# FP4 weights of layer 0 unpacked from byte planes, with sign-extending conversions on ScalarE and one VectorE bit operation

### Which function is being tuned?

```python
NVFP4_LUT = [0.0, 0.5, 1.0, 1.5, 2.0, 3.0, 4.0, 6.0, 0.0, -0.5, -1.0, -1.5, -2.0, -3.0, -4.0, -6.0]

def dequant_nvfp4(W_packed, scales, block=32):   # W_packed: int32 [N, K//2]
    low = W_packed & 15
    high = W_packed >> 4 & 15
    vals = NVFP4_LUT[jnp.stack([low, high], axis=-1).reshape(N, -1)]
    return (vals.reshape(N, K // block, block) * scales[:, :, None]).reshape(N, K)

gate = xt @ Wg.T;  up = xt @ Wu.T                # Wg, Wu: 2048 x 256
inter = gelu(gate) * up
out = inter @ Wd.T                               # Wd: 256 x 2048
...
x = x + s * silu(out)
```

### What was edited?

The codes come as byte planes (uint8) prepared from the int32's bytes by layout alone, one load of 256 KB for each matrix in place of two of 512 KB, all three issued near the start. ScalarE makes three passes for a unit in place of one: byte times 16 into 16 bits; the byte read as int8 into int16 (high nibble, sign-extended); the low byte of the first result read as int8 into int16 (low nibble, sign-extended). VectorE then makes one operation, a shift left by 5 and a mask, in place of four mask-and-shift operations and an OR. In the steps, ScalarE's unit work moves from ahead of the probabilities' upper part to behind it.

```diff
+CODE_BITS = 0x8E00
-        self.codes = [sb(f"codes{m}", [P, MLP], I32) for m in range(3)]
+        self.codes = [sb(f"codes{m}", [P, MLP], U8) for m in range(3)]
-        self.packed = sb("packed", [P, 2, HALF0], U16)
-        self.code, self.sign = sb("code", [P, 2, HALF0], U16), sb("sign", [P, 2, HALF0], U16)
+        self.shifted = sb("shifted", [P, HALF0], U16)
+        self.spread = sb("spread", [P, 2, 2, HALF0], U16)
+        self.code = sb("code", [P, 2, HALF0], U16)
...
-                def load_codes(u):
-                    m, half = UNITS[u]
-                    cols = slice(half * HALF0, (half + 1) * HALF0)
-                    if u >= LOADS:
-                        sp.wait_ge(codes_loaded[u % LOADS], 16 * (u // LOADS))
-                    sp.dma_start(fp4.codes[m][:, cols], A[f"codes{m}"][:, cols]).then_inc(codes_loaded[u % LOADS], 16)
+                def load_codes(m):
+                    sp.dma_start(fp4.codes[m][:, :], A[f"codes{m}"][0]).then_inc(codes_loaded[m], 16)
...
                 load_codes(0)
                 sp.dma_start(qst[:, :, 2 * D:3 * D], w0[:, :, 2 * D:3 * D]).then_inc(vo_loaded, 16)
+                for m in (1, 2):
+                    load_codes(m)
...
-                load_codes(1)
                 spread_scales(1)
-                load_codes(2)
...
                 for u in range(3, len(UNITS)):
-                    load_codes(u)
                     spread_scales(u)
...
-                def unit_pack(u):
+                def unit_high_nibble(u):
                     m, half = UNITS[u]
-                    act.wait_ge(codes_loaded[u % LOADS], 16 * (u // LOADS + 1))
+                    byte = fp4.codes[m][:, half * HALF0:(half + 1) * HALF0]
+                    act.wait_ge(codes_loaded[m], 16)
+                    if u:
+                        act.wait_ge(spread_done, 3 * u)
+                    act.activation(fp4.shifted[:, :], byte, ACT.Copy, scale=16.0).then_inc(spread_done, 1)
                     if u >= 2:
                         act.wait_ge(code_ready, u - 1)
-                    act.activation(fp4.packed[:, u % 2, :],
-                                   fp4.codes[m][:, half * HALF0:(half + 1) * HALF0].bitcast(U8)[:, 0:4 * HALF0:4],
-                                   ACT.Copy).then_inc(pack_done, 1)
+                    act.activation(fp4.spread[:, u % 2, 1, :].bitcast(I16), byte.bitcast(I8), ACT.Copy).then_inc(spread_done, 1)
+                def unit_low_nibble(u):
+                    act.wait_ge(spread_done, 3 * u + 1)
+                    act.activation(fp4.spread[:, u % 2, 0, :].bitcast(I16),
+                                   fp4.shifted[:, :].bitcast(I8)[:, 0:2 * HALF0:2], ACT.Copy).then_inc(spread_done, 1)
...
                 ln.copy_out(act, 0)
-                unit_pack(0)
+                unit_high_nibble(0)
                 act.wait_ge(vo_loaded, 16)
                 act.activation(wqkv[:, 0, :, 2 * D:3 * D], qst[:, :, 2 * D:3 * D], ACT.Copy).then_inc(qkvo_hi, 1)
+                unit_low_nibble(0)
...
                 projected_hi(3)
-                unit_pack(1)
+                unit_high_nibble(1)
+                unit_low_nibble(1)
                 projected_hi(4)
...
-                    for u in late_units(s - 1):
-                        if u + 1 < len(UNITS):
-                            unit_pack(u + 1)
                     for i in piece_steps(s):
                         piece_hi(i)
                     if 0 <= h < P_HI_ON_ACT:
                         probs_hi(act, h)
                     if s == 1:
-                        unit_pack(2)
+                        unit_high_nibble(2)
+                        unit_low_nibble(2)
+                    for u in late_units(s - 1):
+                        if u + 1 < len(UNITS):
+                            unit_high_nibble(u + 1)
+                            unit_low_nibble(u + 1)
                     if 0 <= f < NCH0:
                         act.wait_ge(ga_r, f + 1)
...
                 def unit_bits(u):
-                    byte = fp4.packed[:, u % 2, :]
-                    dve.wait_ge(pack_done, u + 1)
+                    dve.wait_ge(spread_done, 3 * u + 3)
                     if u:
                         dve.wait_ge(w_done, 4 * u)
-                    for nib, (mask, up, sign, top) in enumerate(((0x07, 9, 0x08, 12), (0x70, 5, 0x80, 8))):
-                        done(dve.tensor_scalar(fp4.code[:, nib, :], byte, mask, up, ALU.bitwise_and, ALU.logical_shift_left))
-                        done(dve.tensor_scalar(fp4.sign[:, nib, :], byte, sign, top, ALU.bitwise_and, ALU.logical_shift_left))
-                    done.wait(dve)
-                    dve.tensor_tensor(fp4.code[:, :, :], fp4.code[:, :, :], fp4.sign[:, :, :], ALU.bitwise_or).then_inc(code_ready, 1)
+                    dve.tensor_scalar(fp4.code[:, :, :], fp4.spread[:, u % 2, :, :], 5, CODE_BITS,
+                                      ALU.logical_shift_left, ALU.bitwise_and).then_inc(code_ready, 1)
```

More of the change, by code:

```diff
@@ L12 @@
 U8 = mybir.dt.uint8
+I8 = mybir.dt.int8
+I16 = mybir.dt.int16
 FP8 = mybir.dt.float8e3
@@ L315, in layer0 @@
             sem(n) for n in ("qk_loaded", "vo_loaded", "biases_loaded", "other_loaded", "constants_made"))
-        codes_loaded = [sem(f"codes_loaded{u}") for u in range(LOADS)]
+        codes_loaded = [sem(f"codes_loaded{m}") for m in range(3)]
         scales_loaded = [sem(f"scales_loaded{u}") for u in range(LOADS)]
         each_loaded, each_split, each_out = sem("each_loaded"), [sem(f"each_part{a}") for a in range(2)], sem("each_out")
-        pack_done, bits, code_ready, w_done = sem("packed"), sem("bits"), sem("code_ready"), sem("w_done")
+        spread_done, bits, code_ready, w_done = sem("spread"), sem("bits"), sem("code_ready"), sem("w_done")
         qkvo_hi, qkvo_lo = sem("qkvo_hi"), sem("qkvo_lo")
@@ L1889, in fp4 @@
             s = scales.T[:, order]
-        return c.reshape(P, MLP), s.reshape(P, P)
+        byte_planes = np.ascontiguousarray(c.astype("<i4")).reshape(P, MLP, 1).view(np.uint8).transpose(2, 0, 1)
+        return byte_planes, s.reshape(P, P)
     host = {}
```

### What does the profiler show before the change?

How to read it: one execution, slowest core, us unless ns; L and a number is a source line. 1 busy time by engine, 2 the same in 40 slices (tenths; PEclk the granted TensorE clock), 3 DMA queues, 4 the chain that set the end, 5 groups by cost and what they waited for, 6 DMA issues and landing times. The chain is left out here.

```text
span 359.9 us, 7332 instructions; the slowest of 8 cores (351.9 to 359.9 us)
## 1 busy us (share of the span) xinstructions
PE 309.5 (86%) x2757; PEld 209.1 (58%) x2757; DVE 284.1 (79%) x634; ACT 209.4 (58%) x373; POOL 179.4 (50%) x119
## 2 busy tenths in 40 slices
PE   5697559899699888999878999698999889897995
PEld 1243124455246445566456787575787787875884
DVE  5969985999999756888678789999997854867444
ACT  4357534585355667655667677375688747444322
POOL 8572224455347447551446646255467863757010
PEclk9899957999699999999999999899999999998999
DMA  7472594000003012120233132112234341560000
GB/s 206 110 185 87 142 240 129 1 4 2 0 1 114 5 51 71 58 63 2 61 152 117 60 112 66 62 60 91 93 101 153 108 117 69 182 177 15 2 2 29
DMA packets 16071, 29.69 MB, mean 82 GB/s; under 512 B 2850, under 2 KB 10532, under 8 KB 16036
## 3 DMA queue, kind: packets, MB, share of 16 engines
q1 hardware_dynamic: 16036, 29.22, 26.9%
HBM read 27.94 MB, written 1.25 MB: 81 GB/s over the span
## 5 line engine op out<-in xcount | busy, mean ns | idle before, releaser
L566 POOL TENSOR_TENSOR b_pT<-b_ex,b_pT 128x1280 f16<-128x1280 f32 x16 | 42.2, 2636 | 29.6 <-ACT b_pT L407 29.6
L86 PE MATMUL bank<-s_xT,b_wffn 128*128 128x512 f16 x192 | 50.2, 403 | 2.8 <-DVE b_g L1071 2.8
L1343 POOL TENSOR_TENSOR a_pn<-a_ex,a_pn 128x768 f16<-128x768 f32 x16 | 26.4, 1649 | 43.2 <-DVE a_pn L1624 43.2
L1224 POOL TENSOR_TENSOR s_w<-s_stage_pieces,s_w 128x1600 f16<-128x1600 f32 (+2 forms) x13 | 39.6, 3049 | 15.6 <-ACT s_w L1215 15.1
L889 ACT ACTIVATE b_ex<-bank 128x512 f32<-128x512 f32 (+1 forms) x48 | 21.8, 526 | 32.1 <-PE bank L630 32.1
L395 POOL TENSOR_TENSOR b_hT<-b_gp,b_hT 128x512 f16<-128x512 f32 x15 | 19.9, 1325 | 37.8 <-ACT b_hT L895 37.8
L86 PE MATMUL bank<-s_xo,s_w 128*128 128x256 f16 x300 | 36.5, 279 | 0.0
L86 PEld LDWEIGHTS bank<-s_xo,s_w 128*128 128x128 f16 x300 | 30.1, 100 | 4.1
L86 PEld LDWEIGHTS bank<-s_xT,b_wffn 128*128 128x128 f16 x192 | 17.6, 102 | 23.7 <-issue 4.4
L961 DVE CUSTOM_DVE_ANT_0 b_masked<-bank,b_causal 128x512 bf16<-128x512 f32 (+1 forms) x64 | 27.4, 485 | 2.4 <-PE bank L598 2.4
L86 PE MATMUL bank<-b_wdown,b_hT 128*128 128x256 f16 x192 | 23.6, 273 | 2.6 <-POOL b_hT L395 2.4
(11 more groups left out here) (232 smaller groups left out, 737.5 us busy)
## 6 DMA issues: line engine op xcount, KB each, us to landing
s_stage_pieces<-in_w SPq DMA_DIRECT2D x8, 800.0 KB, 4.4
fp_codes<-in_codes SPq DMA_DIRECT2D x6, 512.0 KB, 8.3
s_stage_pieces<-in_w SPq DMA_DIRECT2D x4, 768.0 KB, 5.0
b_stage<-in_wqk SPq DMA_DIRECT2D x4, 512.0 KB, 4.0
s_stage_pieces<-in_wo SPq DMA_DIRECT2D x4, 512.0 KB, 3.6
s_stage_pieces<-in_wqk SPq DMA_DIRECT2D x4, 512.0 KB, 4.3
fp_scale_hi<-scale_rows_hi SPq DMA_DIRECT2D x6, 256.0 KB
fp_scale_lo<-scale_rows_lo SPq DMA_DIRECT2D x6, 256.0 KB
```

The costliest lines, as they stand in the source:

```text
L86: mm = pe.matmul(out, lhs[c][a], rhs[c][b], start=start and c == 0 and i == 0, stop=stop and c == n - 1 and i == 2, skip_group_check=True)
L566: pool.tensor_tensor(pT[:, h % 2, 1, :], ex[:, h % 2, :], pT[:, h % 2, 0, :], ALU.subtract).then_inc(p_lo, 1)
L1224: eng.tensor_tensor(lo, full, hi, ALU.subtract).then_inc(self.lo_done, 1)
L1343: pool.tensor_tensor(pn[:, n % 2, 1, :], ex[:, n % 2, :], pn[:, n % 2, 0, :], ALU.subtract).then_inc(pn_lo, 1)
```

### How fast was the old version?

| | us |
|---|---|
| time, median of 3 runs | 360.04 (359.01 to 362.2) |
| the profiled execution's own time | 361.66 |
| its span on the slowest core | 359.9 |
| PE / DVE / ACT / POOL busy | 309.5 / 284.1 / 209.4 / 179.4 |
| load of one unit's codes (512 KB), median to landing | 8.3 |

### What did the forecast say?

VectorE was taken to set the pace where the change acts. Its 10 us saved, less 3 us given back, plus 1 us left from clock against collision, took 360.0 to 352.0 us, range 347.0 to 357.5 us.

### What happened to the run time?

Slower: a run takes 0.84% more time than it did.

| | before | changed |
|---|---|---|
| time, median of 20 runs each, us | 360.02 | 363.42 |
| ratio, with its 95% interval | | 1.0084 (1.0055 to 1.0113) |
| DVE / ACT busy in the profile, us | 284.1 / 209.4 | 272.6 / 220.6 |
| HBM read, MB | 27.94 | 25.58 |

The kernel is slower, by 3.0 us by the ratio. VectorE's work fell by 11.5 us and the loads by 2.36 MB, as intended; ScalarE's work rose by 11.2 us. None of that saving is in the time. The medians include executions in which one half of the chip ran at a lower clock; every ratio and interval here is of the others.

The account below looks back on a forecast made before the run.

Parts of the forecast that it names:

- The early loads, softening the clock and causing a collision: Smaller, earlier code loads: clock gain of 1 to 3 us against 2 us eaten by GpSimd meeting VectorE; 1 us left.
- VectorE's shorter bit work: Bit work of each unit: 2.0 us saved, so 10 us of VectorE over units 1 to 5.
- ScalarE's two added passes a unit: Two more passes between gelu's first operation and tanh, 2.1 us a unit; about 3 us given back in all.
- The costs of the operations: In a unit: one VectorE operation of about 0.75 us replaces 2.73 us; each added ScalarE pass takes 1.06 us.
- Counting the 10 us saved on VectorE whole: Units 1 to 5: VectorE sets the pace, so its saved 10 us counts fully before ScalarE's 3 us.
- two windows in which VectorE was 98% busy: VectorE busy 9.83 of 10 us from 38 to 48 us and 8.84 of 9 us from 84 to 93 us.
- 2.1 us come back behind unit 4: Unit 4's step: VectorE already waited 0.29 us for tanh, so the added 2.1 us return nearly whole.
- At the units other than 1 and 4: There VectorE reaches its tanh operand later than ScalarE does, so the added passes give nothing back.
- The gain hoped for in the clock around 48 to 57 us: After the gap, shorter TensorE starvation softens the clock of 0.50, worth an estimated 1 to 3 us.
- the meeting of GpSimd and VectorE: Probabilities up to 7.5 us earlier let GpSimd's subtraction meet VectorE's 16-bit multiplications, which may eat 2 us.
- a way to the other side: ScalarE's 10.5 us ahead of tanh and exponentials stall VectorE, GpSimd blocks multiplications twice: about 364 us; slower: 0.06.

### Why was the prediction wrong?

The forecast was 352.0 us, between 347.0 and 357.5; the changed kernel took 363.42 us, by the ratio 0.84% more than before. The main cause of the loss is the place of ScalarE's work: three passes of 1.07 us stand in one block between gelu's square and its tanh in ScalarE's queue. With this block moved behind tanh (for units 3 to 5), nothing else changed, the kernel took 357.84 us, by the ratios 4.7 us less, and 0.5% under the kernel before. The second cause, 1.8 us, is that GpSimd's subtraction for the probabilities' lower part runs into VectorE's products of unit 2. The early loads and the probabilities' new place ahead of unit 3's passes brought it there; with those passes ahead of the probabilities again the kernel took 359.68 us, and the gap from head 1 to 2 was 2.7 us shorter.

The forecast was a sum of three terms, and each missed in the same direction. The early loads, softening the clock and causing a collision, were put at 1 us of gain; put alone into the kernel before they cost 3.8 us. VectorE's shorter bit work was put at 10 us of gain; with one ScalarE pass a unit it gave 6.2 us (this includes moving that pass behind the probabilities). ScalarE's two added passes a unit were put at 3 us; they cost 5.4 us. Added in this order the measured terms give the 3.0 us of loss. In another order they would be of other size, as the next points show.

Point by point:

- The costs of the operations were right. VectorE's bit work for a unit fell from 2.73 us to 0.69 us (forecast 0.75), and each added ScalarE pass took 1.07 us (forecast 1.06).
- Counting the 10 us saved on VectorE whole was the step that failed first. It was read from two windows in which VectorE was 98% busy. With the five operations put back into the changed kernel, 10 us of VectorE work cost 2.8 us (0.3 to 5.3 us by the intervals). In unit 3's step VectorE saved its 2 us and then waited 2.12 us for gelu's square, which ScalarE makes behind exponentials that TensorE had not yet delivered. VectorE's saving shows only where TensorE had waited for its maxima: at the gaps from head 1 to 2 (1.4 us shorter) and 6 to 7 (1.0 us).
- What ScalarE's added passes give back was put at 3 us and measured 5.4 us: leaving the two added passes of each unit out took the kernel to 357.48 us. The place was foreseen (2.1 us come back behind unit 4, and VectorE did wait 2.18 us for tanh in place of 0.29), but the chain was followed no further than VectorE. Its product frees TensorE's next gate matrices, TensorE idled for 1.69 us, and behind this the granted clock was 0.57 of full from 79 to 87 us on the slowest core. From head 5 to 6 the step grew from 6.2 us to 7.6 us on the three cores that kept their clock, to 8.7 us on one and to 10.2 us on the four that lost it longest. With the block behind tanh, or with one pass a unit, all 8 cores kept 1.00 there.
- The passes of unit 2 were not in the sum. They delay head 1's exponentials by 1.9 us (median of 8 cores, 3.5 to 5.4 us from head 0 to head 1; with one pass a unit it is 3.5 us again).
- At the units other than 1 and 4 the forecast had VectorE reach its tanh operand later than ScalarE, so that nothing would come back. This held at unit 3. At unit 5's passes VectorE did wait, 0.45 us on core 2, and TensorE stood still for 1.46 us.
- The gain hoped for in the clock around 48 to 57 us did not come: on core 2 it was 0.64 before and 0.58 after. It was set against the meeting of GpSimd and VectorE as if both were sure and of like size. But the starvation that was to be shortened did not shorten much: TensorE waited 5.3 to 7.8 us for the maxima before and 5.7 to 6.5 us after. In the changed kernel GpSimd's subtraction moved from 51 us or later to 45 us, and one VectorE product took 3.08 us in place of 0.69. With the early loads alone this wait was 7.9 to 10.1 us. ScalarE's 7.50 us wait for codes, which looked like waste, had kept the two apart. With the two apart again, by unit 3's passes, TensorE's wait on core 2 fell to 4.14 us and its clock there was 0.71.
- The forecast also named a way to the other side (passes ahead of tanh, GpSimd blocking products, 364 us). Its parts are what happened, but not all of them: the added passes cost time at units 2, 4 and 5 and not at unit 3, and one product more was held, not two. That its 364 us lie 0.6 us from the measured time is partly luck. Slower by over 1% was given a chance of 0.06, within 1%, where the result fell, 0.14, although the trace before already showed the wait for tanh, the order of the queue and a product of 3.10 us beside a GpSimd subtraction at 38.7 us.

The Trainium skill, SBUF — State Buffer, section "SBUF: two separate sides", says of the port pair that VectorE and GpSimd share that it is locked for a whole instruction, also by a VectorE operation with two inputs in SBUF against a GpSimd one that reads SBUF, and that the other blocks fully. The traces agree: the product that began 0.07 us behind GpSimd's 2.61 us subtraction ended 0.54 us after it, while VectorE's maxima from PSUM, which ran beside the same subtraction where unit 3's passes went first, kept their 0.69 us.

The Trainium skill, Perfetto Trace Analysis, section "Optimizing Scalar/DVE Operations", says that with a saturated DVE, moving some work to Scalar may make sense. The runs bear this out only with the order mended: with the passes behind tanh and unit 3's ahead of the probabilities the kernel took 356.86 us against 359.27, a ratio of 0.9929; as changed it lost 0.84%.

What stays open: why the clock drops on some cores and not on others behind the same idle time (in the kernel with unit 3's passes ahead the cores that lost it were others than in the changed one), where half of the loss by the early loads arises, and what the best place for unit 2's passes is, which was not tried.

### What carries over to other kernels?

When work moves from a full engine to one with idle time, look at what stands behind its new place in the queue, and follow that one instruction to the engine that needs it: the same passes cost 4.7 us ahead of tanh that they did not cost behind it. A busy share in a window is not the pace of a stage; put the old work back and see what it costs, here 2.8 us for 10; and do so in the kernel that will be used, as the same work was worth up to 6.2 us where ScalarE had less to do. Before a wait is removed, ask which two operations it keeps apart: the earlier loads of the codes cost 1.06% by themselves.

### What did the runs show of the hardware?

- A VectorE operation that starts just behind a GpSimd subtraction with f32 inputs is held until that ends: products of 0.69 us took 3.08 to 3.10 us and a bitwise OR of 1.23 us took 3.65 us beside subtractions of 2.60 to 2.62 us. A shift-and-mask with one input, 0.42 us alone, was held too: it took 2.73 us on core 7 of the kernel with the early loads alone. VectorE's maxima of scores in PSUM, beside the same subtraction, were not held (0.69 us).
- ScalarE's pass over 1024 columns took 1.04 to 1.08 us whether it read uint8 with a stride of four, uint8 in a row, or int8 with a stride of two.
- One VectorE shift-and-mask over 2048 16-bit columns took 0.69 us, and one over 1024 columns took 0.42 us whether it kept three bits or one.
- A TensorE idle time of 1.69 us, the same on all 8 cores, was followed by a granted clock of 0.57 or 0.58 over 8 us on cores 0, 2, 4 and 6 and of 0.79 on core 5, while cores 1, 3 and 7 kept 1.00. In the kernels without this idle time all 8 cores kept 1.00 in that window. A shorter idle time was no guard: on core 2 of the kernel before the clock was 0.57 from 91 to 99 us behind idle times of 0.88 and 0.46 us.
